# Decoder FFN with fake quantisation: up's products stored in DRAM and read back

**Trace summary.** How to read it: one execution, slowest core, us unless ns; L and a number is a source line. 1 busy time by engine, 2 the same in 40 slices (tenths; PEclk the granted TensorE clock), 3 DMA queues, 4 the chain that set the end, 5 groups by cost and what they waited for, 6 DMA issues and landing times. The chain is left out here.

```text
span 1960.3 us, 38950 instructions
## 1 busy us (share of the span) xinstructions
PE 1627.7 (83%) x15019; PEld 1084.2 (55%) x15028; DVE 1223.6 (62%) x2269; ACT 1026.2 (52%) x1570; POOL 465.6 (24%) x508
## 2 busy tenths in 40 slices
PE   5999938999975999997959999993999999326665
PEld 4777726666553444446846666652667776214443
DVE  7865415778732459765536676751656765158997
ACT  4878712766551459562215666660256666125655
POOL 1254440034443000001210111121002222324443
PEclk9999965999996999998979999996689999657888
DMA  3232226566520000000034444423345542210000
GB/s 114 89 95 80 83 58 131 134 156 154 121 89 13 0 1 1 0 1 0 1 69 85 81 84 87 91 41 78 94 117 135 139 134 80 80 46 17 21 21 28
DMA packets 235629, 139.65 MB, mean 71 GB/s; under 512 B 113984, under 2 KB 234560, under 8 KB 235456
## 3 DMA queue, kind: packets, MB, share of 16 engines
q1 hardware_dynamic: 235456, 137.26, 28.2%
HBM read 76.92 MB, written 60.29 MB: 70 GB/s over the span
## 5 line engine op out<-in xcount | busy, mean ns | idle before, releaser
L642 DVE TENSOR_REDUCE self_neg_max<-self_bank 128x2 f32<-128x512 f32 x256 | 158.8, 683 | 110.5 <-PE self_bank L429 110.4
L642 DVE TENSOR_REDUCE shared_neg_max<-shared_bank 128x2 f32<-128x512 f32 x256 | 160.0, 680 | 98.1 <-PE shared_bank L429 98.1
L642 DVE TENSOR_REDUCE cross_neg_max<-cross_bank 128x2 f32<-128x512 f32 x256 | 160.1, 682 | 75.7 <-PE cross_bank L429 75.2
L1283 PE MATMUL ffn_banks<-ffn_x_turned,up_turned 128*128 128x512 f32 x384 | 166.2, 593 | 0.0
L511 ACT ACTIVATE cross_probs<-cross_bank 128x512 f32<-128x512 f32 x256 | 134.1, 599 | 51.3 <-PE cross_bank L421 51.0
L511 ACT ACTIVATE self_probs<-self_bank 128x512 f32<-128x512 f32 x256 | 135.0, 599 | 48.1 <-PE self_bank L421 47.1
L511 ACT ACTIVATE shared_probs<-shared_bank 128x512 f32<-128x512 f32 x256 | 133.4, 601 | 49.9 <-PE shared_bank L421 49.7
L429 PE MATMUL cross_bank<-cross_rows 16*128 16x256 f32 x1024 | 143.1, 445 | 6.5 <-DMA cross_rows<-turned 6.5
L421 PE MATMUL cross_bank<-cross_rows 17*128 17x256 f32 x1024 | 134.2, 408 | 10.6 <-ACT cross_probs L511 5.3
L429 PE MATMUL shared_bank<-shared_k_rows,shared_rows 16*128 16x256 f32 x1024 | 135.8, 419 | 3.2 <-DMA shared_rows<-shared_rows_turned 2.1
L429 PE MATMUL self_bank<-self_rows 16*128 16x256 f32 x1024 | 132.9, 404 | 4.5 <-DMA self_rows<-self_rows_turned 4.4
(11 more groups left out here) (238 smaller groups left out, 3533.9 us busy)
## 6 DMA issues: line engine op xcount, KB each, us to landing
phase_heads<-phase_heads_t SPq DMA_DIRECT2D x16, 512.0 KB, 2.8
turned<-cross_xc_t SPq DMA_DIRECT2D x16, 512.0 KB, 5.6
cross_rows<-turned SPq DMA_DIRECT2D x64, 128.0 KB, 3.9
cross_heads<-cross_heads_t SPq DMA_DIRECT2D x16, 512.0 KB, 4.3
self_rows_turned<-self_qk_t SPq DMA_DIRECT2D x16, 512.0 KB, 3.0
self_rows<-self_rows_turned SPq DMA_DIRECT2D x64, 128.0 KB, 4.1
shared_heads<-shared_heads_t SPq DMA_DIRECT2D x16, 512.0 KB, 2.9
x_all<-in__x_dram SPq DMA_DIRECT2D x16, 256.0 KB, 3.7
```

The costliest lines, as they stand in the source:

```text
L642: nc.vector.tensor_reduce(neg_max[:, u % 2, plain_head(i), :], bank("plain", u * H + i)[:, :].rearrange("p (t s) -> p t s", t=NT), AXX, AL ...
L1283: mm = nc.tensor.matmul(pair_of(job)[:, i % 2, :], w[:, dt, m * P:m * P + P], x_turned[:, dt, c * CHUNK:c * CHUNK + CHUNK], start=(dt == 0 ...
```

**Starting point.**

| what | value |
|---|---|
| median time | 1969.47 us |
| profiled execution, its own time | 1962.06 us |
| its span | 1960.3 us |
| granted TensorE clock, mean | 0.894 of full speed |
| busy PE, DVE, ACT | 83%, 62%, 52% of the span |
| first pass (gate), a pair on PE | 3.43 us |
| second pass: first round of gate on ACT, last peak of silu done on DVE | 717.1 us, 803.4 us |
| second pass, a pair on DVE | 3.39 us (three operations, 1.13 us from start to start) |
| third pass: first product, last peak on DVE | 813.8 us, 889.2 us |
| third pass, a pair | 3.43 us, after the first six |
| PE idle ahead of the last scale | 8.25 us |
| DMA in the FFN | 0 to 1 GB/s |

**Reference program.**

```python
def act_qdq(x):                       # 16 bits
    qmax = 2.0 ** (ACT_BITS - 1) - 1.0
    scale = jnp.maximum(jnp.max(jnp.abs(x)) / qmax, 1e-12)
    return jnp.clip(jnp.round(x / scale), -qmax - 1.0, qmax) * scale
# weights w_gate, w_up (768 x 256), w_down (256 x 768)
# gate = act_qdq(x) @ w_gate.T        up = act_qdq(x) @ w_up.T
# g = act_qdq(gate); silu = act_qdq(g * fixed_qdq_u16(sigmoid(g)))
# out = act_qdq(silu * act_qdq(up)) @ w_down.T, then residual and LayerNorm
```

**Modification.** Up is computed once. In the second pass ScalarE copies each pair of banks to one of two stages in SBUF (`up_stage`), VectorE takes the peak from the stage, and the sync engine's queue stores it in DRAM (512 KB a pair, 12.6 MB in all). Once all products of up are done, the 24 pairs are read back into eight buffers (`up_back`, in the room of `x_turned`), and ScalarE rounds them from there. The third pass of up's products is gone. The stages lie in the room of `up_int` and of the transposed weights of gate.

```diff
+        up_stage = (up_int[...].bitcast(F32)..., gate_space)
+        up_back = late.rearrange("p (k a s) -> p k a s", a=2, s=CHUNK)
+        up_dram = nc.dram_tensor("ffn_up", [PAIRS, P, 2, CHUNK], F32, kind="Internal").ap()
+        BACK = 8
...
-                    pe.wait_ge((gate_kept, up_peaked, up_rounded, z_done)[part], q + 1)
+                    pe.wait_ge((gate_kept, up_kept, z_done)[part], q + 1)
...
-            for i in range(N):
-                products(2, up_t, i, up2_ready)
-                if i == 1:
-                    turn_peak(K_UP)
-                if i == 3:
-                    spread_scales(K_UP)
-                if i == 5:
-                    turn_peak(K_SILU)
-                if i == 7:
-                    spread_scales(K_SILU)
+            for k in (K_UP, K_SILU):
+                turn_peak(k)
+                spread_scales(k)
...
+        @block.sync
+        def _(sp):
+            for q in range(PAIRS):
+                sp.wait_ge(up_kept, q + 1)
+                sp.dma_start(up_dram[q], up_stage[q % 2]).then_inc(up_saved[q % 2], 16)
+            sp.wait_ge(up_ready, PAIRS)
+            for q in range(PAIRS):
+                sp.wait_ge(up_saved[q % 2], 16 * (q // 2 + 1))
+                wait(sp, up_rounded, q - BACK + 1)
+                sp.dma_start(up_back[:, q % BACK, :, :], up_dram[q]).then_inc(up_in[q % BACK], 16)
...
+            def keep_up(q):
+                act.wait_ge(up_ready, q + 1)
+                wait(act, up_saved[q % 2], 16 * (q // 2))
+                wait(act, up_peaked, q - 1)
+                nc.scalar.activation(up_stage[q % 2], pair_of(PAIRS + q), ACT.Copy).then_inc(up_kept, 1)
             def round_up(q):
-                act.wait_ge(up2_ready, q + 1)
+                act.wait_ge(up_in[q % BACK], 16 * (q // BACK + 1))
                 wait(act, prod_done, q - 2)
-                nc.scalar.activation(up_int[:, q % RING, :, :], pair_of(2 * PAIRS + q), ACT.Copy, scale=per_scale_of(K_UP)).then_inc(up_rounded, 1)
+                nc.scalar.activation(up_int[:, q % RING, :, :], up_back[:, q % BACK, :, :], ACT.Copy, scale=per_scale_of(K_UP)).then_inc(up_rounded, 1)
...
             round_gate(0)
+            keep_up(0)
             for q in range(PAIRS):
                 take_sigmoid(q)
                 if q + 1 < PAIRS:
                     round_gate(q + 1)
+                    keep_up(q + 1)
                 round_sigmoid(q)
             act.wait_ge(scales_ready, K_UP + 1)
+            act.wait_ge(up_saved[0], 16 * (PAIRS // 2))
...
             def see_up(q):
-                dve.wait_ge(up_ready, q + 1)
-                see(K_UP, q, pair_of(PAIRS + q), up_peaked)
+                dve.wait_ge(up_kept, q + 1)
+                see(K_UP, q, up_stage[q % 2], up_peaked)
```

More of the change, by code:

```diff
@@ L1210, in fake_quant_ffn @@
         sig_int = sig[:, :, :, :].bitcast(I32)
+        gate_space = gate_t[:, :, :].rearrange("p t h -> p (t h)")[:, 0:2 * CHUNK].rearrange("p (a s) -> p a s", a=2)
+        up_stage = (up_int[:, 0:2, :, :].rearrange("p k a s -> p (k a s)").bitcast(F32).rearrange("p (a s) -> p a s", a=2), gate_space)
+        up_back = late.rearrange("p (k a s) -> p k a s", a=2, s=CHUNK)
+        up_dram = nc.dram_tensor("ffn_up", [PAIRS, P, 2, CHUNK], F32, kind="Internal").ap()
+        BACK = 8
         silu_int = sig[:, 0, :, :].rearrange("p a s -> p (a s)").bitcast(I16).rearrange("p (k a s) -> p k a s", k=2, a=2)
@@ L1224, in fake_quant_ffn @@
         gate_ready, gate_kept, gate_peaked = sem("gate_ready"), sem("gate_kept"), sem("gate_peaked")
-        up_ready, up_peaked = sem("up_ready"), sem("up_peaked")
+        up_ready, up_peaked, up_kept = sem("up_ready"), sem("up_peaked"), sem("up_kept")
+        up_saved, up_in = [sem(f"up_saved{k}") for k in range(2)], [sem(f"up_in{k}") for k in range(BACK)]
         gate_rounded, sig_ready, sig_rounded, silu_done, silu_peaked = (sem(n) for n in ("gate_rounded", "sig_ready", "sig_rounded", "silu_done", "silu_peaked"))
-        up2_ready, up_rounded, silu_rounded, prod_done, prod_peaked = (sem(n) for n in ("up2_ready", "up_rounded", "silu_rounded", "prod_done", "prod_peaked"))
+        up_rounded, silu_rounded, prod_done, prod_peaked = (sem(n) for n in ("up_rounded", "silu_rounded", "prod_done", "prod_peaked"))
         o_rounded, o_done, down_ready, z_done = (sem(n) for n in ("o_rounded", "o_done", "down_ready", "z_done"))
@@ L1318, in _ @@
             for c in range(CHUNKS):
-                job = 3 * PAIRS + c
+                job = 2 * PAIRS + c
                 wait_free(job)
@@ L1487, in add_residual @@
                 dve.wait_ge(down_ready, c + 1)
-                nc.vector.scalar_tensor_tensor(z[:, c % 2, :, :], pair_of(3 * PAIRS + c).rearrange("p a (t d) -> p (a t) d", d=D), scale_of(K_OUT),
+                nc.vector.scalar_tensor_tensor(z[:, c % 2, :, :], pair_of(2 * PAIRS + c).rearrange("p a (t d) -> p (a t) d", d=D), scale_of(K_OUT),
                                                x_all[:, c * TILES:c * TILES + TILES, :], ALU.mult, ALU.add).then_inc(z_done, 1)
```

**Estimate beforehand.** ScalarE was to bound the second pass at about 3.96 us a pair, VectorE the third at 2.27. The terms 13 - 5 - 19 + 2 = -9 us gave 1960.5 us, range 1950 to 1976.

**Effect.** The edit saved 0.52% of the run time.

The changed kernel takes 1956.45 us, the median of 20 runs, against 1966.7 us for the kernel before in 20 runs beside them. The ratio is 0.9948 (95% interval 0.9929 to 0.9967), that is 10.2 us less (6.5 to 14.0). The profiled executions have spans of 1949.4 and 1960.3 us, 10.9 us apart. The forecast of 1960.5 us was counted from the first three runs of the kernel before, 1969.47 us; of the 4.0 us between forecast and measurement, 2.8 are this lower starting point and 1.2 the change.

A forecast was written before the change was run, and what follows sets the result against it.

The forecast's parts named there:

- ScalarE would bound the second pass: Second pass: a fourth ScalarE activation a pair, the PSUM copy, makes ScalarE bound it at about 3.96 us a pair; plus 13 us.
- the 3.14 us of the three operations: Second pass before: ScalarE's three activations start 1.06, 0.94 and 1.14 us after one another, before a wait of 0.25.
- two tiny products queued behind up's second products: Between the passes: VectorE's waits of 3.42 and 2.69 us for these products are gone; minus 5 us.
- the third pass would gain 19 us: Third pass: VectorE's two operations set 2.27 us a pair, not TensorE's 3.43; about 17 pairs gain 1.17 us each.
- the reads keep up: Third pass: at 248 GB/s, 512 KB take about 2.1 us; eight pairs are read ahead, even 2.8 would cost few us.
- TensorE's long idle time would cost 2 us: Before down's products: TensorE idles about 60 us in place of 8, and they may start at a lower clock; plus 2 us.
- The way to slower: Third pass: 24 reads one after another at 4.3 us take 103 us, ending some 40 us later; kernel 2000 us; slower 0.18.

**Why the prediction was right.**

The main cause of the outcome: in the FFN's third pass TensorE computed up's products again at 3.43 us a pair; ScalarE waited for it and VectorE for ScalarE. With the products read back, VectorE's own 2.26 us a pair bounds the pass, 55.3 us in place of 75.4. With up's second products left out, no copy and no DMA, the pass gained the same 20.1 us and the time ahead of it the same 4.8, and the kernel took 1936.27 us against 1960.73. Of these 24.9 us, 13.7 are paid back one pass earlier, by a copy on ScalarE, and 0.7 ahead of down.

- That ScalarE would bound the second pass at about 3.96 us a pair, plus 13 us: right in mechanism and size. It measured 3.93 us and plus 13.7 us, and with the copy alone, no DMA and up still computed twice, the pass took the same 100.07 us. The way to the number has a gap: the 3.14 us of the three operations and 0.95 for the copy add up to 4.09 and not 3.96, which would be 3 us more over 24 pairs. The 3.14 holds two distances between starts (1.06 and 0.94 us) but for the third operation its duration of 1.14, because a wait follows it; without the wait it takes 1.04 us. So it is partly luck that the term came so close. What kept it close was to go by distances between starts and not by durations: the copy lasts 1.04 us in the mean but takes 0.90. The durations of the four operations are 4.49 us by their means (1.18, 1.18, 1.09 and 1.04); summed they would have promised a loss 13 us larger (24 x 0.56), and a slower kernel. By the Trainium skill, "ScalarE: Activation LUTs", section "What ACT_TABLE_LOAD costs", an activation with immediate scale takes 186 ns + 0.833 ns an element and consecutive ones overlap by about 93 ns; for 1024 elements an estimate from this is 1.04 us and 0.95 us from start to start. The trace agrees with the duration, 1.00 to 1.08 us, while this copy out of PSUM took 0.90 us from start to start, an overlap of 0.10 to 0.18.
- That two tiny products queued behind up's second products cost 5 us between the passes: right, 10.36 us became 5.54.
- That the third pass would gain 19 us: right in mechanism, 20.1 us in size. The prediction counted 17 pairs with a gain of 1.17 us, which is 19.9 us and not 19; 20.1 / 1.17 is 17.2 pairs.
- That the reads keep up: right, with a margin far wider than thought. The rate taken from the whole kernel's queue, 248 GB/s and 2.1 us for 512 KB, was too low: with eight reads allowed at once it moved 420 GB/s, 1.25 us each. The queue's mean before was over packets of 583 bytes (137.26 MB in 235,456); this change moves its 25.17 MB in 6,144 packets of 4 KB, beside 768 under 512 bytes. That the packets' size makes the difference was not tested. The kernel with all its stores and reads taken out had the same third pass, 55.30 us.
- That TensorE's long idle time would cost 2 us at a lower clock ahead of down: the term that was mis-sized, 0.7 us. The granted clock was indeed 0.50, the level of 1.2 GHz, through the third pass. But before the change it had fallen to 0.50 as well, while TensorE stood idle for 8.25 us ahead of the last scale, so down started at that level in both kernels. What differs is when the clock came back to 1.00: 3.6 us after down's first product before, 5.0 us after. In these 1.4 us TensorE ran at half speed, which is the 0.7 us by which the first chunk came later, 17.72 us after the last peak in place of 17.05. The other runs follow the same line and not the idle time: with one read buffer (116 us idle) the clock was back after 3.1 us and the chunk came after 16.78; without up's second products (57 us idle) 4.8 and 17.61; without DMA (57 us idle) 5.5 and 18.00; with the copy alone, up still computed twice (8.25 us idle), 5.5 and 17.98. What sets that moment stays open, so the 0.7 us is not shown to be a cost of the change.
- The way to slower, reads one after another at 4.3 us and a kernel of 2000 us: the condition was false, and the price nearly right. With a single read buffer a pair took 4.8 us, a read of 3.6 and a rounding of 1.15, and the kernel 2004.5 us (one run). Eight buffers keep it from coming about.

The terms as measured, +13.7 - 4.8 - 20.1 + 0.7, give -10.5 us (-10.6 before rounding); the timed runs give -10.2 us (-6.5 to -14.0). The prediction's own terms, +13 - 5 - 19 + 2, miss these by 0.7, 0.2, 1.1 and 1.3 us. That the total is off by only 1.2 to 1.6 us is in part luck: the second pass's loss and the third pass's gain were both taken too small, and the clock too dear.

**What to carry to other kernels.**

Recomputing in place of storing is paid on the engine that recomputes: look whether that engine paces the pass, and what paces it once the recomputation is gone; the gain is the difference of the two paces and not the engine's busy time (TensorE lost 80 us of busy time here, the kernel 10). The store's price was here not the bytes but the instruction that brings the data out of PSUM: put it on an engine with slack in that pass, and where there is little, add distances between starts. A read back is priced by its rate when enough are under way, and by its latency when each waits for the one before: here 1.25 us a read against 4.8 us a pair, of which the read was 3.6.

**What the runs showed of the hardware.**

- One core's queue reading DRAM in 4 KB packets moved 420 GB/s, with a DMA share of 1.03 on the windows' row. The Trainium skill, "HBM Reference", section "Specifications (TRN2)", names about 425 GB/s for a core that streams alone, bounded by its 16 DMA engines, and 358 GB/s as its share with both cores of a pair streaming. The trace agrees with the first; no run here shows the second.
- Stores at 127 to 134 GB/s and reads at up to 420 GB/s did not lengthen what ScalarE or VectorE do: with and without them the second pass took 100.07 us and the third 55.31 and 55.30, and ScalarE's busy time was 96.00 and 95.99 us in the second, 48.58 and 48.52 in the third.
- TensorE's granted clock had fallen to 0.50 in idle times of 7.7, 8.25, 57 and 116 us alike. Down then started at 0.50 each time and took 16.78 to 18.00 us to its first chunk, over idle times from 8 to 116 us, the shortest after the longest idle time; the stretch was longer by half of what the clock stayed longer at 0.50 (3.1 to 5.5 us from down's first product). In the copy's run, with the clock down after 7.7 us of idle time in mid-kernel, eight matmuls took 6.36 us in place of 3.70.
- Activations' durations on ScalarE crept up over the second pass (the copy 1.00 to 1.08 us, without DMA as well) while their starts stayed 3.93 us apart from pair to pair. The cause is open.
